# Passing the first group of the second attention from the sums to the scores in three pieces

**Profiler page.** One profiled execution on the slowest core, in us unless ns is written; L12 is line 12 of the kernel. 1 busy time (PEld: TensorE's weight loads), 2 busy tenths in 40 slices (PEclk: granted clock), 3 DMA queues, 4 the chain that ended last, 5 costly groups with the idle time before them and its releaser, 6 DMA issues.

```text
span 1756.3 us, 43979 instructions
## 1 busy us (share of the span) xinstructions
PE 1543.9 (88%) x14968; PEld 1244.4 (71%) x14968; DVE 1334.7 (76%) x2901; ACT 1095.4 (62%) x3516; POOL 1093.3 (62%) x1111
## 2 busy tenths in 40 slices
PE   7999999999999999989968777998985179999966
PEld 6888888888888888866647663565654179998955
DVE  6889999989899989876624444788876258887876
ACT  5888888888888888843325544555551056666610
POOL 5676667676766676746735564657777736666642
PEclk9999999999999999989989987999995589999989
DMA  8400000000000000021245435112223955554456
GB/s 240 129 13 20 20 21 20 20 20 17 14 20 20 20 20 20 8 97 71 87 147 171 142 112 168 49 59 82 77 71 114 321 169 162 164 160 144 130 202 277
DMA packets 103082, 167.67 MB, mean 95 GB/s; under 512 B 20223, under 2 KB 75980, under 8 KB 102480
## 3 DMA queue, kind: packets, MB, share of 16 engines
q1 hardware_dynamic: 77136, 105.37, 19.6%
q0 software_dynamic: 22272, 56.15, 8.7%
q10 hardware_dynamic: 3456, 3.34, 0.6%
HBM read 95.31 MB, written 75.76 MB: 97 GB/s over the span
## 4 chain that ended last, share of the span: by engine, by line
PE 66%; issue 10%; DVE 8%; POOL 7%; DMA 2%; SPq 2%; another core or an unknown queue 2%; ACT 1%; ACTq 1%; DVEq 0%; POOLq 0%
PE layers_banks L321 14%; PE layers_banks L292 13%; PE layers_banks L307 9%; PE layers_banks L888 8%; PE layers_banks L899 5%; PE layers_banks L275 3%; PE layers_banks L281 3%; POOL l_rows_in L1180 3%; PE layers_banks L1270 3%; POOL l_by_token L1008 2%; PE layers_banks L876 2%; PE layers_banks L1283 1%; PE layers_banks L2159 1%; DMA l_rows_in<-layers_arena,l_routing_group_slots 1%
## 5 line engine op out<-in xcount | busy, mean ns | idle before, releaser
L466 POOL TENSOR_TENSOR w_down<-w_down,layers_arena 128x1024 f32<-128x1024 f32 x256 | 483.8, 1895 | 233.1 <-DVE layers_arena L420 232.1
L387 ACT ACTIVATE w_down<-layers_banks,layers_arena 128x256 f32<-128x256 f32 x1024 | 469.5, 499 | 2.4 <-DVE layers_arena L414 2.4
L1008 POOL DMA_INDIRECT l_by_token<-layers_arena x240 | 244.1, 1017 | 189.9 <-issue 112.8
L425 DVE COPY w_down<-layers_banks 128x1024 f32<-128x1024 f32 x256 | 312.3, 1220 | 40.9 <-PE layers_banks L307 36.6
L414 DVE TENSOR_REDUCE layers_arena<-layers_banks 128x4 f32<-128x1024 f32 x256 | 309.5, 1209 | 26.8 <-PE layers_banks L292 26.6
L292 PE MATMUL layers_banks<-layers_arena 64*128 64x256 f32 x2048 | 279.7, 385 | 1.8 <-ACT w_down L387 1.1
L321 PE MATMUL layers_banks<-w_down,layers_arena 128*64 128x256 f32 x2048 | 250.5, 386 | 1.6 <-DVE w_down L425 1.3
L387 ACT ACTIVATION_READ_ACCUMULATOR w_down<-layers_banks,layers_arena 128x1 f32 x1024 | 238.1, 233 | 0.0
L888 PE MATMUL layers_banks<-layers_arena 128*128 128x128 f32 x1600 | 206.4, 282 | 26.1 <-ACT layers_arena L931 20.5
L1180 POOL DMA_INDIRECT l_rows_in<-layers_arena,l_routing_group_slots x192 | 191.0, 995 | 57.6 <-issue 45.6
L307 PEld LDWEIGHTS layers_banks<-ident,w_down 64*128 64x128 f32 x4096 | 169.3, 138 | 77.2 <-issue 71.5
(11 more groups left out here) (227 smaller groups left out, 2567.2 us busy)
## 6 DMA issues: line engine op xcount, KB each, us to landing
layers_arena<-l_rows_in SPq DMA_DIRECT2D x240, 136.0 KB
weights<-l_by_token SPq DMA_DIRECT2D x32, 512.0 KB, 9.5
layers_arena<-in_ctx SPq DMA_DIRECT2D x64, 128.0 KB, 2.8
layers_arena<-l_by_token SPq DMA_DIRECT2D x32, 256.0 KB, 2.7
weights<-in_w_gu SPq DMA_DIRECT2D x16, 512.0 KB
l_rows_in<-zeros SPq DMA_DIRECT2D x1, 4352.0 KB
x_sb<-in_x SPq DMA_DIRECT2D x32, 128.0 KB, 2.5
w_down<-in_w_down SPq DMA_DIRECT2D x1, 4096.0 KB
```

Of the source, the lines that this page charges most:

```text
L387: last = nc.scalar.activation(prob[:, n % 4, c, :], ps_s[:, n % 2, c, :], ACT.Exp, bias=negmax[:, n % 2, c:c + 1], accum_out=sums[:, n % 2 ...
L425: nc.vector.tensor_copy(prob_t[:, n // 2 % 2, n % 2, :, :, :].rearrange("p k c (d s) -> p d (k c) s", d=2), ps_t[:, :, :, :].rearrange("p ...
L466: nc.gpsimd.tensor_tensor(prob[:, n % 4, :, :], prob[:, n % 4, :, :], rsum[:, n % 2, :].unsqueeze(2).to_broadcast([P, 4, A_N]), ALU.mult). ...
L1008: pool.indirect_dma_start(m.by_token, bass.IndirectOffsetOnAxis(ap=place, axis=0), outs[:, r % OUTS, b, :], None, bounds_check=T * m.K - 1 ...
```

**Timings so far.**

- time before, median of 3 runs: 1711.27 us (1706.15 to 1711.58)
- span of the profiled execution, first to last instruction: 1756.3 us
- the profiled execution's own time: not recorded apart from its span
- mean granted TensorE clock: 0.942
- TensorE matmul busy: 1543.9 us (88%)
- VectorE busy: 1334.7 us (76%)
- ScalarE busy: 1095.4 us (62%)
- GpSimd busy: 1093.3 us (62%)
- chain that ended last, by engine: PE 66%, issue 10%, DVE 8%, POOL 7%, DMA 2%

**Computes.**

```python
x = x + _L0_xattn_ref(_layernorm(x), ctx_2048, ...)
x = x + _L0_ffn_ref(_layernorm(x), ...)                 # 16 experts, 2 for each token
x = x + _L1_xattn_ref(_layernorm(x), ctx_2048, mask_BxS2_ik0, ...)
x = x + _L1_ffn_ref(_layernorm(x), ...)                 # 32 experts, 4 for each token

def _L1_xattn_ref(hidden_states, audio_tokens, attention_mask, Wq, bq, ...):   # 16 heads of 16
    q, k, v = proj(hs, Wq, bq, S), proj(at, Wk, bk, T), proj(at, Wv, bv, T)
    scores = jnp.clip(jnp.einsum('bhsd,bhtd->bhst', q, k) / scale, -50.0, 50.0)
    scores = jnp.clip(jnp.where(attend, scores, -10000.0), -50.0, 50.0)
    probs = softmax(scores)
    delta = rs * (einsum('bhst,bhtd->bhsd', probs, v) @ Wo.T + bo)
    return layernorm(delta) * ln_gamma + ln_beta
```

**Modification.** Tile 0, tile 1 and tiles 2 and 3 each pass from the sums through statistics, power, apply, transpose, copy, queries and masked copies on their own, with four semaphores of their own. The scores of tiles 0 and 1 are taken before the pipeline's first step, which then leaves out the scores of tile 1. The values of tile 1 come behind the queries of tile 0. There is one more use of `ps_q` ahead of the pipeline (7 instead of 6; the counters start one lower). VectorE adds the parts of tiles 5, 6 and 7 after it has clipped the scores of tile 0. GpSimd makes three powers instead of one for the group. What is computed is unchanged.

```diff
--- before.py
+++ after.py
@@ -1546,6 +1546,8 @@
     bank_made, bank_free = ph.sem("bank_made"), ph.sem("bank_free")
     USES = 8
     prepared = ph.sem("prepared")
+    first_dve, first_pool, first_pe, first_act = (ph.sem("first_" + n) for n in ("dve", "pool", "pe", "act"))
+    FIRST_PIECES = ((0, 1), (1, 2), (2, 4))
     LG, LT = 4, 4
     BODY = 2 * GT
 
@@ -1593,8 +1595,8 @@
             sp.dma_start(parts[:, t % HELD, :, :],
                          before.by_token[t * P * 2:(t + 1) * P * 2, :].rearrange("(p k) h -> p k h", k=2))\
               .then_inc(parts_loaded[t % HELD], 16)
-        sp.sem_inc(bank_made, 2)
-        sp.sem_inc(bank_free, 2)
+        sp.sem_inc(bank_made, 1)
+        sp.sem_inc(bank_free, 1)
         before_copied(sp)
         load(0, 0)
         load(0, 1)
@@ -1645,6 +1647,9 @@
             keys_ready(pe, it, r // GT)
             gdone(pe, q_apart_ready, it, r // GT)
             tdone(pe, clip_ready, it, r - 1)
+            make_scores(it, r)
+
+        def make_scores(it, r):
             for f in range(KT):
                 for strip in range(2):
                     rows = slice(strip * S, (strip + 1) * S)
@@ -1696,7 +1701,7 @@
             u = value_use(r)
             if texists(it, r + 2):
                 values(it, r + 2, u)
-            if texists(it, r + 1):
+            if r > 0 and texists(it, r + 1):
                 scores(it, r + 1)
             if j == 0 and gexists(it, g + 1):
                 transposes(it, g + 1, xa, xa_ready, ((xt_ready, -1), (xft_ready, -3)), xa_t_made)
@@ -1721,15 +1726,47 @@
                 rt.make_ranks(pe, it, g - 2, gdone)
 
 
-        values(0, 0, -6)
+        def first_transposes(n):
+            j0, j1 = FIRST_PIECES[n]
+            if n == 2:
+                gdone(pe, xa_ready, 0, 0)
+            else:
+                pe.wait_ge(first_dve, 4 * (n + 1))
+            for j in range(j0, j1):
+                for kt in range(KT):
+                    last = nc.tensor.transpose(ps_x[:, kt, j * P:(j + 1) * P], xa[:, j, kt * P:(kt + 1) * P], ident[:, :])
+            last.then_inc(xa_t_made if n == 2 else first_pe, 1)
+
+        def first_queries(n, u):
+            j0, j1 = FIRST_PIECES[n]
+            width = (j1 - j0) * P
+            if n == 2:
+                gdone(pe, xt_ready, 0, 0)
+            else:
+                pe.wait_ge(first_act, 2 * n + 1)
+            use_done(pe, bank_free, 0, u - 1)
+            for f in range(KT):
+                for kt in range(KT):
+                    last = nc.tensor.matmul(ps_q[:, f * width:(f + 1) * width], w["q"][:, kt, f * P:(f + 1) * P],
+                                            xt[:, kt, j0 * P:j1 * P], start=(kt == 0), stop=(kt == KT - 1))
+            last.then_inc(bank_made, 1)
+
+        values(0, 0, -7)
         for f in range(KT):
-            keys(0, 0, f, f - 5)
+            keys(0, 0, f, f - 6)
+        pe.wait_ge(opened, 1)
+        first_transposes(0)
+        first_queries(0, -4)
         values(0, 1, -3)
-        pe.wait_ge(opened, 1)
-        transposes(0, 0, xa, xa_ready, (), xa_t_made)
-        for f in range(KT):
-            queries(0, 0, f, f - 2)
-        scores(0, 0)
+        pe.wait_ge(first_act, 2)
+        make_scores(0, 0)
+        first_transposes(1)
+        first_queries(1, -2)
+        first_transposes(2)
+        pe.wait_ge(first_act, 4)
+        tdone(pe, clip_ready, 0, 0)
+        make_scores(0, 1)
+        first_queries(2, -1)
         run(pe, step)
 
 
@@ -1821,17 +1858,49 @@
                 if j == 2 and gexists(it, g + 1):
                     take_apart(it, g + 1, f, value_use(r - 1) + 1 + f, (2, 3))
 
+        def first_copy(n):
+            j0, j1 = FIRST_PIECES[n]
+            if n == 2:
+                gdone(act, xa_t_made, 0, 0)
+            else:
+                act.wait_ge(first_pe, n + 1)
+            nc.scalar.activation(xt[:, :, j0 * P:j1 * P], ps_x[:, :, j0 * P:j1 * P], ACT.Copy)\
+                .then_inc(xt_ready if n == 2 else first_act, 1)
+
+        def first_copy_queries(n, u):
+            j0, j1 = FIRST_PIECES[n]
+            width = (j1 - j0) * P
+            use_done(act, bank_made, 0, u)
+            for f in range(KT):
+                last = nc.scalar.activation(q_t[:, f, j0 * P:j1 * P], ps_q[:, f * width:(f + 1) * width], ACT.Identity,
+                                            bias=w["bq"][:, f:f + 1], scale=C_DH ** -0.5)
+            last.then_inc(bank_free, 1)
+
+        def first_take_apart(n, u):
+            j0, j1 = FIRST_PIECES[n]
+            use_done(act, bank_free, 0, u)
+            for f in range(KT):
+                for h in range(4):
+                    last = nc.scalar.activation(q_apart[:, 0, f, h, j0 * P:j1 * P], q_t[:, f, j0 * P:j1 * P], ACT.Copy,
+                                                scale=w["strip_mask"][:, h:h + 1])
+            last.then_inc(q_apart_ready if n == 2 else first_act, 1)
+
         act.wait_ge(prepared, 2)
-        copy_values(0, 0, -6)
+        copy_values(0, 0, -7)
         for f in range(KT):
-            copy_keys(0, 0, f, f - 5)
+            copy_keys(0, 0, f, f - 6)
+        act.wait_ge(opened, 1)
+        first_copy(0)
+        first_copy_queries(0, -4)
+        first_take_apart(0, -4)
         copy_values(0, 1, -3)
-        act.wait_ge(opened, 1)
-        copy_transposed(0, 0, xt, xa_t_made, xt_ready, xt_reader)
-        for f in range(KT):
-            copy_queries(0, 0, f, f - 2)
-            take_apart(0, 0, f, f - 2, (0, 1, 2, 3))
+        first_copy(1)
+        first_copy_queries(1, -2)
+        first_take_apart(1, -2)
+        first_copy(2)
         exponentials(0, 0)
+        first_copy_queries(2, -1)
+        first_take_apart(2, -1)
         run(act, step)
 
 
@@ -1937,19 +2006,48 @@
             if texists(it, r - 1):
                 delta_statistics(it, r - 1)
 
-        for t in range(GT):
-            add_parts(t)
-        dve.wait_ge(added_by_dve, GT)
-        statistics(0, 0, stats_a, mv_a, vare_a, steps_a)
-        for t in range(GT, GT + 2):
-            add_parts(t)
-        apply_a(0, 0)
-        for t in range(GT + 2, 2 * GT):
+        def first_statistics(n):
+            j0, j1 = FIRST_PIECES[n]
+            dve.wait_ge(added_by_dve, j1)
+            for j in range(j0, j1):
+                last = nc.vector.bn_stats(stats_a[:, j, :], x_sb[:, j, :])
+            last.then_inc(first_dve, 1)
+            dve.wait_ge(first_dve, 4 * n + 1)
+            dve.sem_inc(passed, 1)
+            for j in range(j0, j1):
+                last = nc.vector.bn_aggr(mv_a[:, j, :], stats_a[:, j, :])
+            last.then_inc(first_dve, 1)
+            dve.wait_ge(first_dve, 4 * n + 2)
+            nc.vector.tensor_scalar(vare_a[:, j0:j1], mv_a[:, j0:j1, 1], EPS, None, ALU.add).then_inc(first_dve, 1)
+
+        def first_apply(n):
+            j0, j1 = FIRST_PIECES[n]
+            if n == 2:
+                gdone(dve, rstd_a_ready, 0, 0)
+            else:
+                dve.wait_ge(first_pool, n + 1)
+            for j in range(j0, j1):
+                last = nc.vector.tensor_scalar(xa[:, j, 0:H], x_sb[:, j, :], mv_a[:, j, 0:1], rstd_a[:, j:j + 1],
+                                               ALU.subtract, ALU.mult)
+            last.then_inc(xa_ready if n == 2 else first_dve, 1)
+
+        add_parts(0)
+        first_statistics(0)
+        add_parts(1)
+        first_apply(0)
+        first_statistics(1)
+        add_parts(2)
+        first_apply(1)
+        add_parts(3)
+        first_statistics(2)
+        add_parts(4)
+        first_apply(2)
+        clip(0, 0)
+        for t in range(GT + 1, 2 * GT):
             add_parts(t)
         dve.wait_ge(added_by_dve, 2 * GT)
         statistics(0, 1, stats_a, mv_a, vare_a, steps_a)
         apply_a(0, 1)
-        clip(0, 0)
         run(dve, step)
 
 
@@ -2007,8 +2105,16 @@
             if j == 2 and gexists(it, g + 2):
                 deviation(it, g + 2, vare_a, rstd_a, steps_a, xa_ready, rstd_a_ready)
 
-        for q in range(2):
-            deviation(0, q, vare_a, rstd_a, steps_a, xa_ready, rstd_a_ready)
+        def first_deviation(n):
+            j0, j1 = FIRST_PIECES[n]
+            pool.wait_ge(first_dve, 4 * n + 3)
+            nc.gpsimd.tensor_tensor(rstd_a[:, j0:j1], vare_a[:, j0:j1], sb["minus_half"][:, 0:1].to_broadcast([P, j1 - j0]),
+                                    ALU.pow).then_inc(rstd_a_ready if n == 2 else first_pool, 1)
+
+        pool.sem_inc(steps_a, 3)
+        for n in range(len(FIRST_PIECES)):
+            first_deviation(n)
+        deviation(0, 1, vare_a, rstd_a, steps_a, xa_ready, rstd_a_ready)
         pool.wait_ge(added_by_dve, BY_DVE)
         for t in range(BY_DVE, BY_DVE + GT):
             add_parts(t)
```

**Forecast.** A latency chain through four engines at the second attention's start, not any engine's throughput, was taken as the bound. 4 to 5 us gained less 1 to 2 lost gave 3 us net: 1708.3 us, range 1702 to 1713.5.

**After the run.** The kernel needs nearly the same time, 0.24% less.

The changed kernel takes 1707.28 us (median of 15 runs, 1703.49 to 1708.79); the kernel before took 1711.27 us beside it (15 runs). The ratio is 0.9976, 95% interval 0.9968 to 0.9983: 4 us less, within the 0.3% up to which the forecast spoke of no clear change. Two more measurements of the same pair gave 0.9989 (0.9980 to 0.9998) and 0.9986 (0.9976 to 0.9996), so the gain is 2 to 4 us.

What follows compares the result with a forecast made beforehand.

Steps and rivals of the forecast that it cites:

- Tile 0 some 12 us earlier: Start of the second attention: tile 0 goes ahead alone, its scores starting near 1069, some 12 us earlier.
- ScalarE's short copies: Masking before the scores: 24 short copies instead of 8 of 512 columns, about 2 us more in all.
- The last masks near 1083: Piece 2 masked near 1083, so tile 2's scores come near 1084 to 1085 instead of 1089.59, 4 to 5 us earlier.
- The half clock: TensorE at granted 0.50 while its work is sparse; shorter pieces keep it sparse longer, about 1 us lost.
- GpSimd's late start: GpSimd's additions start near 1077.5 instead of 1072.95, but it reaches step 2's first deviation only some 2 us earlier.
- The rival in which GpSimd stays late: GpSimd late through all additions, residuals wait: loss of about 3 us, 1714 us; slower by over 0.3% given 0.08.
- A shift of the start reaches the end: The pipeline behind the second attention's start should keep the 3 us net gain, since it shifts its start.

**Why the prediction came out right, and which of its sizes were off.**

**What the change does.** The main cause of the gain is that the scores of tiles 0 and 1 and the first exponential no longer wait for the masks of the whole group. With the pieces kept but those scores put back behind the last masks, the kernel took 1709.99 us where the changed kernel took 1706.59 on the same chip; as ratios to the kernel before 1.0011 (1.0000 to 1.0021) and 0.9986 (0.9976 to 0.9996), 4.3 us apart. How this divides between the two scores and the exponential was not tried. The pieces by themselves cost about 2 us (1.0011 and, on another chip, 1.0015). The net is the 2 to 4 us that were measured (ratios 0.9989, 0.9986 and 0.9976). In the traces: from the last masks to the scores of tile 3 it is 16.0 us before and 10.5 us after the change, 5.5 us saved, while the last masks themselves end 2.9 to 5.5 us later. The scores of tile 3 thus start 0, 1.4 and 2.6 us earlier in the three traces of the changed kernel, somewhat less than the timed gain; the rest of the timed gain was not found in the traces.

**Forecast and range.** The prediction was 1708.3 us, 3 us less than before, with 0.67 for a change within 0.3%. Measured were 1707.28 us and a gain of 4.0 us, 0.24%. The sum behind it was 4 to 5 us gained at tile 2's scores, less about 1 us for TensorE's clock and up to 1 us for GpSimd.

**Tile 0 some 12 us earlier, and little of it reaching the end: right.** Its scores moved from 22.5 to 9.7 us after VectorE's first addition, 12.8 us.

**ScalarE's short copies cost 2 us more: right in kind, 3.1 us.** The 24 copies took 2.45 + 2.44 + 3.31 = 8.2 us against 2 x 2.56 = 5.1 us.

**The last masks near 1083 and tile 2's scores at 1084 to 1085, 4 to 5 us earlier: the step that was off.** Against the first addition that is 23.7 and 25 to 26 us. The masks ended at 27.9 us in the first trace and 25.3 in the third, and tile 2 came at 29.8, 28.4 and 27.1 us in three traces of the same kernel, 0.5 to 3.2 us earlier than the 30.3 of before. Against the forecast of 23.7 us the masks are 1.6 to 4.2 us late. The copies, 3.1 us more instead of 2, account for 1.1 us of that; the rest lies in the clock and in the turns between TensorE and ScalarE, and was not separated.

**The half clock, about 1 us more than before: about right on average, but it hid a larger cost.** In the chain of the pieces TensorE has nine turns (transposes, queries, the values of tile 1, scores). In the first trace all of them run at the granted 0.50: 1.99 us for the scores that take 1.09 at full clock, 3.78 for the queries of piece 2 that take 1.99. In the other two traces the last one or two turns are at or partly at full clock. With seven idle matmuls in its gaps, about 6 us of filler in all, the clock stayed at 1.00, the scores of tile 3 came at 32.5 instead of 38.4, 37.0 and 35.8 us, and the kernel took 1703.41 us where the changed kernel took 1706.59. So the half clock costs the changed kernel 4.6 us of the start on average (mean of the three 37.1, less 32.5) and 3.2 us of the time.

That is its whole cost, and the forecast's 1 us was only the part that the change adds. The kernel before pays too, in three turns (second trace; the second half of its queries was already at full clock):

```profile
1040.56 1.94 PE L1664 MATMUL layers_banks<-ident,layers_arena 128*128 128x128 f32 x8 [5.45 <-DVE layers_arena L1466]
...
1043.67 3.62 PE L1632 MATMUL layers_banks<-layers_arena,w_q 128*128 128x512 f32 x4 [1.17 <-ACT layers_arena L1781]
...
1048.16 1.95 PE L1632 MATMUL layers_banks<-layers_arena,w_q 128*128 128x512 f32 x4 [0.87 <-ACT weights L1742]
```

Eight such transposes take 1.08 us at full clock, so by an estimate the kernel before loses 0.86 us in the transposes, 1.67 in the queries and 0.89 in the scores (1.98 against 1.09), 3.4 us in all. The three traces of the changed kernel lose 5.9, 4.5 and 3.3 us against the one at full clock, so the change adds about 2.5, 1.1 and 0 us, 1.2 on average. No run kept the kernel before at full clock, so this stays an estimate.

**Why the same kernel starts at three speeds.** The granted clock returned to full 23.7 us after the first addition in one trace, 16.2 us after it (with one more dip from 19.6 to 23.0) in the second, 16.3 us after it in the third; tile 3's scores followed, 38.4, 37.0, 35.8. In all three TensorE's matmuls from the first transposes on started at the same distances from the first addition, within 0.02 us, until the clock came back. Ahead of them the first two traces are alike as well, while in the third the second pair of key matmuls ran at half clock (3.75 us against 1.95). In the Trainium skill, "TensorE: Matmul & The Clock Gate", section "What's actually happening", this is called "run-variable", depending on the phase of the clock gate at the kernel's start. The first two traces agree with that: the same work at the same distances, and a clock that came back 7.5 us apart.

**GpSimd's late start, up to 1 us of loss: no loss was found.** Its first addition did move to 18.6 us, 4.7 to 4.9 us later than before (forecast: 1077.5 - 1059.27 = 18.2). But with VectorE's three additions put first, GpSimd started 2.5 us earlier, its idle time ahead of its first power in the pipeline grew from 1.80 to 4.22 us, and the time stayed (1707.02 against 1707.44 us). The rival in which GpSimd stays late and turns the gain into a loss needed that idle time to be gone and something to wait for it. The first did happen, the second did not: in the third trace of the changed kernel there was no idle time left, and with the clock kept at full GpSimd took the power 2.1 us after its input was ready, but VectorE came to the result 1.2 us after it was done. With the additions put first there, too, the time stayed (1703.31 against 1703.41 us). The rival was priced at 1714 us, just outside the forecast's own range.

**A shift of the start reaches the end: right, and tested.** With VectorE's first addition in the kernel before held back by 4.2 us, tile 3's scores came 3.3 us and the end 3.5 us later, and the timed ratio was 1.0035 (1.0022 to 1.0048).

So the mechanism was right, a chain whose head start reaches the end, and the number came out in part by luck: the forecast put the advance at tile 2 at 4 to 5 us where 0.5 to 3.2 were measured, and charged up to 1 us for GpSimd where none was found.

**What stays open.** The end of the profiled executions moves by up to 4 us at the same start (684.7 and 688.8 us after the first layer's last expert matmul, for two kernels whose tile 3 lies 0.6 us apart). The pieces with late scores end early in their first trace, 692.1 us, but that execution was the fastest of its 11, 1705.53 us against a median of 1711.37; in the second trace, near its median, the end is at 694.5. What varies behind the attention's start was not separated. Nor was it tried whether the pieces are worth anything at full clock, since no run kept the kernel before at full clock. By the estimate above its tile 3 would come near 35.0 us against 32.5.

**What to carry to other kernels.**

Splitting the first group of a pipeline pays with the work that it takes from behind the last piece, not with the lead of the first tile: here tile 0's lead was 12.8 us, the work taken from behind the last masks 5.5 us, and in the timed runs about half of what the early scores give, 4.3 us, went to smaller copies and more turns between two engines. Measure such a start from its trigger to the first step at which both pipelines do the same work, in several traces. Where TensorE has only short turns in a chain, look at the granted clock first: idle matmuls that fit its gaps brought 3.2 us on top of the change, where the change itself had brought 2.0 us on that chip. Their number has to come from the gap's length over the measured time of one: with 8, 2 and 5 of them where 4, 1 and 2 fit, the kernel was no faster than without.

**What was not expected of the hardware.**

- One 512-column float32 matmul of the program shows as two entries in the trace and took 0.88 us at full clock (16 entries in 7.03 us), so the fillers were twice as long as reckoned.
- The same program had its granted clock back 7.4 us earlier in one trace than in another, and tile 3's scores 2.6 us earlier.
- The stage of the router and shared expert, far from every edit, lasted 113.3, 113.4 and 116.1 us in three traces of the changed kernel, and 113.9 to 115.6 in three kernels with the old start. A difference of 2 us between two single traces, ahead of the change, says nothing about the change.
